# Attention scores of a two-head unit: sixteen 256-wide products become eight 512-wide ones, with score and P buffers per batch

### What does this kernel compute?

```python
q_c = (c_q @ Wq_up).reshape(b, s, N_HEADS, HEAD_DIM)      # HEAD_DIM = 4
q_r = (x @ Wq_rope).reshape(b, s, N_HEADS, ROPE)          # ROPE = 64
k_c = (c_kv @ Wk_up).reshape(b, s, N_HEADS, HEAD_DIM)
v_c = (c_kv @ Wv_up).reshape(b, s, N_HEADS, HEAD_DIM)
k_r = x @ Wk_rope
scores = (einsum('bqhd,bkhd->bhqk', q_c, k_c) + einsum('bqhd,bkd->bhqk', q_r, k_r)) / scale
attn = softmax(scores, axis=-1)
out = einsum('bhqk,bkhd->bqhd', attn, v_c)
```

### What does the change do?

In the score stage the loop over heads goes into the moving operand: one product takes both heads' 256 queries of one batch against the same keys, and writes a whole bank of 512. `ST`, `PB` and the halves of `PH` and `PL` are indexed by batch instead of head, and P times V reads them at the new place. The number of exps, casts and subtractions, their sizes and the semaphore counts are as they were.

```diff
             if active(i, k, 4):
-                for h in range(2):
-                    wait_unit(pool, m["p_high"], i, k, 4, 2, h + 1)
-                    half_at = slice(1024 * h, 1024 * (h + 1))
-                    nc.gpsimd.tensor_tensor(PL[:, k % 2, half_at], PB[:, h, :], PH[:, k % 2, half_at],
+                for b in range(2):
+                    wait_unit(pool, m["p_high"], i, k, 4, 2, b + 1)
+                    half_at = slice(1024 * b, 1024 * (b + 1))
+                    nc.gpsimd.tensor_tensor(PL[:, k % 2, half_at], PB[:, b, :], PH[:, k % 2, half_at],
                                             ALU.subtract).then_inc(m["p_low"], 1)
...
@@ -1203,7 +1203,7 @@
                     for half_p in (PH, PL):
                         for j in range(4):
                             h, b = j // 2, j % 2
-                            at = 512 * j + S * kt
+                            at = 1024 * b + 512 * kt + S * h
                             last = nc.tensor.matmul(PVO[32 * j:32 * (j + 1), :], VST[:, GT * t5 + 2 * b + kt, h, :],
                                                     half_p[:, (k - 5) % 2, at:at + S], start=(kt == 0 and half_p is PH),
                                                     stop=(kt == 1 and half_p is PL))
@@ -1218,29 +1218,27 @@
                 wait_dma(pe, row_in, i, k, 3, 16)
                 wait_dma(pe, x2_in, i, k, 3, 16)
                 wait_unit(pe, m["q_low"], i, k, 3, 1, 1)
-                for h in range(2):
-                    wait_unit(pe, m["exps"], i, k, 4, 2, h + 1)
-                    for b in range(2):
-                        for kt in range(2):
-                            o = ST[h][:, 512 * b + S * kt:512 * b + S * (kt + 1)]
-                            ks = slice(GW * t3 + S * b + P * kt, GW * t3 + S * b + P * (kt + 1))
-                            qs = slice(S * b, S * (b + 1))
-                            nc.tensor.matmul(o, K1[0:KROW + 1, ks], X1[0:KROW + 1, t3, h, qs], start=True,
-                                             stop=False)
-                            last = nc.tensor.matmul(o, K2[:, ks], X2[:, t3, h, qs], start=False, stop=True)
+                for b in range(2):
+                    wait_unit(pe, m["exps"], i, k, 4, 2, b + 1)
+                    qs = slice(S * b, S * (b + 1))
+                    for kt in range(2):
+                        both = ST[b][:, 512 * kt:512 * (kt + 1)]
+                        ks = slice(GW * t3 + S * b + P * kt, GW * t3 + S * b + P * (kt + 1))
+                        nc.tensor.matmul(both, K1[0:KROW + 1, ks], X1[0:KROW + 1, t3, :, qs], start=True, stop=False)
+                        last = nc.tensor.matmul(both, K2[:, ks], X2[:, t3, :, qs], start=False, stop=True)
                     last.then_inc(m["scores"], 1)
 
         def act_step(act, i, k):
             tg = k % G
 
-            def half_exps(lag, h):
+            def half_exps(lag, b):
                 slot = (k - lag) % 2
-                wait_unit(act, m["scores"], i, k, lag, 2, h + 1)
-                wait_unit(act, m["p_low"], i, k, lag + 1, 2, h + 1)
-                nc.scalar.activation(PB[:, h, :], ST[h], ACT.Exp, scale=SC).then_inc(m["exps"], 1)
+                wait_unit(act, m["scores"], i, k, lag, 2, b + 1)
+                wait_unit(act, m["p_low"], i, k, lag + 1, 2, b + 1)
+                nc.scalar.activation(PB[:, b, :], ST[b], ACT.Exp, scale=SC).then_inc(m["exps"], 1)
                 wait_unit(act, m["pv"], i, k, lag + 2, 1, 1)
-                wait_unit(act, m["exps"], i, k, lag, 2, h + 1)
-                nc.scalar.copy(PH[:, slot, 1024 * h:1024 * (h + 1)], PB[:, h, :]).then_inc(m["p_high"], 1)
+                wait_unit(act, m["exps"], i, k, lag, 2, b + 1)
+                nc.scalar.copy(PH[:, slot, 1024 * b:1024 * (b + 1)], PB[:, b, :]).then_inc(m["p_high"], 1)
 
             if active(i, k, 4):
                 half_exps(4, 1)
```

### What does the profiler show before the change?

How to read it: one execution, slowest core, us unless ns; L and a number is a source line. 1 busy time by engine, 2 the same in 40 slices (tenths; PEclk the granted TensorE clock), 3 DMA queues, 4 the chain that set the end, 5 groups by cost and what they waited for, 6 DMA issues and landing times. The chain is left out here.

```text
span 2832.6 us, 59116 instructions
## 1 busy us (share of the span) xinstructions
PE 2723.6 (96%) x18132; PEld 2248.0 (79%) x18132; DVE 1651.7 (58%) x2825; ACT 1620.3 (57%) x2000; POOL 1496.7 (53%) x1087
## 2 busy tenths in 40 slices
PE   7999999988999999999999999999999985799999
PEld 5878888766888888888888888888888873588887
DVE  7762222267676776776667766766667756622221
ACT  3431122165777887777777887777777870111221
POOL 2450000035777777777777777777777776600000
PEclk9999999989999999999999999999999997899999
DMA  3110000054333333333333333333333336400000
GB/s 130 56 56 19 15 15 15 13 207 124 75 77 78 78 73 79 77 73 75 78 77 74 78 77 77 74 77 75 75 77 77 79 84 217 144 1 15 15 15 16
DMA packets 117143, 200.82 MB, mean 71 GB/s; under 512 B 30561, under 2 KB 48993, under 8 KB 116706
## 3 DMA queue, kind: packets, MB, share of 16 engines
q1 hardware_dynamic: 108786, 184.67, 25.1%
q10 hardware_dynamic: 8304, 15.47, 1.6%
HBM read 89.92 MB, written 41.94 MB: 47 GB/s over the span
## 5 line engine op out<-in xcount | busy, mean ns | idle before, releaser
L1144 POOL TENSOR_TENSOR PL<-PB,PH 128x1024 f16<-128x1024 f32 x512 | 1089.5, 2147 | 410.4 <-ACT PH L1243 405.0
L1267 DVE TENSOR_REDUCE MXS<-psum 128x2 f32<-128x512 f32 x1024 | 657.8, 683 | 2.5 <-PE psum L1168 2.2
L1243 ACT CAST PH<-PB 128x1024 f16<-128x1024 f32 x512 | 535.9, 1047 | 44.6 <-ACT PB L1240 0.4
L1240 ACT ACTIVATE PB<-psum 128x1024 f32<-128x1024 f32 x512 | 522.7, 1021 | 6.9 <-POOL PL L1144 0.7
L1228 PE MATMUL psum<-X,K 89*128 89x256 f32 x2048 | 502.7, 284 | 0.0
L1230 PE MATMUL psum<-X,K 128*128 128x256 f32 x2048 | 501.6, 283 | 0.0
L50 PE MATMUL psum<-XAH,WRH 128*128 128x512 f32 x1024 | 404.7, 395 | 1.7 <-DVE VREST L766 1.4
L51 PE MATMUL psum<-XAH,WRL 128*128 128x512 f32 x1024 | 405.5, 396 | 0.0
L52 PE MATMUL psum<-XAL,WRH 128*128 128x512 f32 x1024 | 403.3, 394 | 0.0
L1228 PEld LDWEIGHTS psum<-X,K 89*128 89x128 f32 x2048 | 392.4, 192 | 11.3 <-issue 0.4
L1230 PEld LDWEIGHTS psum<-X,K 128*128 128x128 f32 x2048 | 393.5, 192 | 9.8
(11 more groups left out here) (141 smaller groups left out, 4276.4 us busy)
## 6 DMA issues: line engine op xcount, KB each, us to landing
X<-X SPq DMA_DIRECT2D x256, 256.0 KB, 2.9
RAW<-in_ffw SPq DMA_DIRECT2D x44, 384.0 KB, 3.1
WRAW<-in_wrope SPq DMA_DIRECT2D x64, 256.0 KB, 3.2
att<-OSB SPq DMA_DIRECT2D x512, 32.0 KB, 1.6
exq<-X SPq DMA_DIRECT2D x16, 512.0 KB, 3.6
exk<-X SPq DMA_DIRECT2D x16, 512.0 KB, 4.0
K<-exk SPq DMA_DIRECT2D x256, 32.0 KB
X<-exq SPq DMA_DIRECT2D x512, 8.0 KB
```

Of the source, the lines that this page charges most:

```text
L1144: nc.gpsimd.tensor_tensor(PL[:, k % 2, half_at], PB[:, h, :], PH[:, k % 2, half_at], ALU.subtract).then_inc(m["p_low"], 1)
L1240: nc.scalar.activation(PB[:, h, :], ST[h], ACT.Exp, scale=SC).then_inc(m["exps"], 1)
L1243: nc.scalar.copy(PH[:, slot, 1024 * h:1024 * (h + 1)], PB[:, h, :]).then_inc(m["p_high"], 1)
L1267: nc.vector.tensor_reduce(MXS[:, (k - 1) % 2, 2 * j:2 * j + 2], MX[j % 2].rearrange("p (q n) -> p q n", q=2), AXX, ALU.max).then_inc(m["ma ...
```

### How long did it take before?

| | before |
|---|---|
| median of 3 runs | 2835.47 us (2835.47 to 2835.57) |
| profiled execution, its own time | 2834.37 us |
| span of its profile | 2832.6 us |
| mean granted TensorE clock | 0.978 |
| TensorE busy | 2723.6 us (96%) |
| TensorE weight loads busy | 2248.0 us (79%) |
| VectorE busy | 1651.7 us (58%) |
| ScalarE busy | 1620.3 us (57%) |
| GpSimd busy | 1496.7 us (53%) |

### Faster or slower?

The kernel needs nearly the same time, 0.31% less.

| | before | changed |
|---|---|---|
| median of the runs taken together | 2835.57 us (7 runs, 2834.13 to 2838.80) | 2827.71 us (7 runs, 2824.18 to 2830.37) |
| profiled execution, its own time | 2834.37 us | 2830.37 us |
| span of its profile | 2832.6 us | 2828.6 us |
| mean granted TensorE clock | 0.978 | 0.976 |
| TensorE busy | 2723.6 us | 2717.0 us |

The ratio is 0.9969, with a 95% interval of 0.9957 to 0.9980: about 9 us less (the two medians stand 7.9 us apart). The changed kernel was profiled in one of its two slowest executions, the kernel before in one of its fastest, so the two spans differ by 4 us only.

The account below looks back on a forecast made before the run. The prediction took TensorE to bound the attention. Sixteen narrow score products at 1.92 us becoming eight wide at 1.85 saves 0.067 us a unit, 17 us over 256 units: 2835.5 - 17 = 2818.5, predicted as 2819 us, range 2812 to 2829.

Parts of the forecast that it names:

- The mechanism: In the attention, TensorE sets the pace; half the score weight loads go, same columns stream, taking 0.067 us from a unit.
- the wide product: Attention scores: eight 512-wide products at the query products' pitch of 0.2317 us take 1.85 us, against 1.92 for sixteen narrow.
- the rest of the program: Outside the attention: no term given; the 17 us over 256 units was taken whole from 2835.5 us.
- The nearest other limit: Ring through the attention's queries, last query product to next: 0.19 us of slack, of which the change uses 0.067; should hold.
- The way to end slower: Attention scores: two-piece moving operand streams slower, say 0.25 us a product, 2.0 us a unit, about 2856 us; slower: chance 0.05.

### Why was the prediction nearly right, and which terms were off?

**The mechanism held, and the gain was about half of the forecast.** The forecast was 2819 us, 17 us less than before; the median was 2827.7 us, inside the stated range of 2812 to 2829 but near its slow end, and the ratio of 0.9969 is about 9 us. The forecast was that TensorE sets the pace of the attention, that it streams the same columns in half as many score products, and that one 512-wide product costs less than two 256-wide ones. With sixteen 256-wide score products a unit took 6.507 us, with eight 512-wide ones 6.460 us, in profiles that repeat to 0.1 us over 1645 us. With the narrow products put back and everything else of the change kept, the kernel took 2836.3 us, a ratio of 0.9998 (0.9989 to 1.0007) to the kernel before, and its units 6.507 us again. So the main cause of the measured gain of some 9 us is the join of two 256-wide products, each with its weight load, into one 512-wide with one load: 1.918 us of scores became 1.871 us, 0.047 us a unit and 12 us over 256 units. Going through the scores batch by batch instead of head by head, with the buffers in that order, is worth nothing. What of the 6 ns a product saved belongs to the product and what to its load, no run separates.

**The first term that was mis-sized: the wide product.** The forecast gave the eight wide score products the pitch, start to start, of 0.2317 us at which six query products of the kernel before stood, 1.85 us, and so came to 17 us in all. They took 1.87 us, 0.2339 us each. The six were no bad sample: over 199 units of the kernel before, the gaps between its 512-wide query products have a mean of 0.2316 us. What failed is that score products stand as close as query products. The difference of 0.018 us a unit is 4.6 us, and all but half a microsecond of what the attention's gain fell short of 17 us. The pitch of a 512-wide product is not a constant in the attention: over the units of the changed kernel its mean by position in the unit lies between 0.224 and 0.240 us, while the narrow score products keep to 0.118 to 0.120 us. Outside the attention, from 300 to 400 us, 512-wide products keep to a mean of 0.2268 us in both kernels. At that pitch eight would take 1.81 us, and by that estimate the change would have saved 0.10 us a unit instead of 0.047. The saving is the small difference of 16 x 0.120 and 8 x 0.234, so 1% on the wide pitch is 28% of it at the forecast's size (0.0185 of 0.067 us). Two reasons were tried. Taking the moving operand in one contiguous piece changed nothing (6.460 us a unit), so the layout of the two heads is free. Taking the 89-row product twice in place of an 89-row and a 128-row one, which leaves the low parts out, brought the mean pitch to 0.2312 us and the kernel to 2818.3 us, but 0.012 of the 0.033 us saved in a unit came from outside the scores, where no operand was changed, and the eight equal products still stood 0.224 to 0.236 us apart. What stretches a wide product in the attention by up to 0.013 us was not found.

The Trainium skill, page "TensorE: Matmul & The Clock Gate", section "Back-to-back issue gap", has for an isolated product N / 2.4 + 2.5 ns, and says that this is too much for a stream of weight loads and products at N = 512, where it has about 131 ns; in the attention of the changed kernel none started closer than 224 ns behind a 512-wide one. By the formula, as an estimate, sixteen of 256 and eight of 512 would differ by 8 x 2.5 = 20 ns a unit, 5 us in all; the traces have 47 ns, since the wide ones start 234 ns apart where the rule gives 216, and the narrow ones 120 where it gives 109. The measurement decides.

**The second term was not in the sum: the rest of the program.** The forecast let the attention's gain through in full. Three comparisons gave ratios of 0.9969, 0.9964 and 0.9965, 9 to 10 us, against 12 us in the attention (each interval alone still reaches 12 us). Two stretches at the lower clock are in all three profiles of the changed kernel and in neither profile of the kernel before. One falls into the drain behind the last unit (mean granted clock 0.72 over 12 us against 1.00) and costs 0.8 us; the other lies near 198 us, ahead of the attention (0.89 over 15 us against 1.00), and costs 1.6 us. Together that is about what is missing, but why they fall there is open: the second is also in the profile of the kernel with the narrow products put back, and the one with contiguous operands, whose attention is as short, has neither (its ratio was 0.9961, 0.9948 to 0.9974). Before the attention as a whole the time varied between 661.5 and 664.2 us in the kernel before and between 665.0 and 667.3 us in the changed one, with the same products there, while two other kernels with eight wide products had 663.0 and 663.8 us. Two profiles of the one kernel and three of the other do not tell a property of the kernel from chance.

**The nearest other limit** was read rightly. The ring goes from the last query product over two ScalarE casts and two VectorE subtractions back to the next query product, which needs the same bank. The forecast gave it 0.19 us of slack; it has 0.14 us left and holds nothing up.

**The way to end slower**, that two-piece operands stream slower, did not occur: with contiguous operands instead of two-piece ones, and nothing else changed, the score part took the same 1.871 us.

### What carries over to other kernels?

Where TensorE is never idle and at full clock, as in this attention, two products against the same weights are worth joining up to a whole bank of 512 columns; it paid 6 ns for each product saved here (47 ns for eight), not the 11 to 13 ns that a narrow product costs above its columns, since the wide one cost more above its own in this loop. When a saving is a small difference between two large sums of pitches, carry the spread of the pitch by place in the loop into the range. More samples of other products would not have helped here: the query products stood at 0.232 us in the mean of many units too, the score products at 0.234 us, and that 1% was a quarter of the saving. Compare profiles by stage, not by span: the attention repeated to 0.1 us, while the stages with a changing clock moved by some us from one execution to the next and hid two thirds of the attention's gain in the first pair.

### What did the runs show of the hardware?

- At the lower granted clock (1.2 GHz) 512-wide products started 0.427 us apart, which is one column a clock. The kernel before, six products from the first row to the second:

```profile
2368.30 0.63 PE L52 MATMUL psum<-WL,XTH 128*128 128x512 f32 x1
...
2370.86 0.63 PE L52 MATMUL psum<-WL,XTH 128*128 128x512 f32 x1
```

- At one column a clock a product of 512 columns is 213 ns at 2.4 GHz and one of 256 is 107 ns. In the attention the wide started every 0.224 to 0.240 us, the narrow of the scores every 0.118 to 0.120 us: 11 to 27 ns above the columns for the wide, 11 to 13 ns for the narrow. From 300 to 400 us, ahead of the attention, the wide ones started every 0.227 us, 14 ns above their columns; VectorE was busy there for 24%, ScalarE for 21% and GpSimd for 1% of the time. So the width alone does not bring the higher cost that wide products had in the attention. Nine products of the kernel before, from the first row to the second:

```profile
401.31 0.39 PE L50 MATMUL psum<-XTH,WH 128*128 128x512 f32 x1
...
403.35 0.39 PE L50 MATMUL psum<-XTH,WH 128*128 128x512 f32 x1
```

- A moving operand of two pieces of 1 KB, starting 2 KB apart, streamed exactly as one of 2 KB (6.460 us a unit both ways).
- Half as many weight loads in the scores took 34 us of load time out of 500 us, and those 500 us of work became 3.6 us shorter: most of the load time lay behind products.
- The first stretch at the lower granted clock behind the attention began at the same place, to 0.1 us, in both profiles of the kernel before (12.3 us behind the last transpose) and in all three of the changed kernel (3.0 to 3.1 us behind it). With the moving operand in one piece it began 12.3 us behind, so eight wide products a unit do not fix the place.
